# Graph attention weights from logarithms of edge counts, with the sums of one tile split around the turning of the next

## What was changed

Instead of a mask, ScalarE takes the logarithm of the counts (with 2^-126 added) once for each tile, and VectorE makes the logarithm of a zero count hugely negative in one pass. The extreme over a tile subtracts the logarithm from the score, so that the exponential already holds the count. The counts are no longer turned, and the turned exponentials are only copied out of PSUM, by ScalarE. The out-degrees come from 25 products of the counts with ones. The sums of heads 0 and 1 of a tile stand ahead of the turning of the next tile, those of heads 2 and 3 behind it. Each tile has its own score buffers. In the last ten chunks of the count ScalarE makes the source one-hots of all ten, not of five. The work of VectorE is put in another order, so that half of the scores of tile 2 come after the maxima of tile 1. The score is no longer negated. In the lists below the parts that only declare buffers and semaphores are left out.

```diff
+SCALAR_LAST = (0, 2, 4, 6, 8)
...
-SPARE = 2
+SPARE = 4
 EARLY = 3
-FAR = 1e30
+FAR = 1e29
+TINY = 2.0 ** -126
+STEEP = 1e28
...
-            nc.gpsimd.tensor_single_scalar(dst_leak[:], g.score_dst[:], -LEAK, ALU.mult).then_inc(leaked, 1)
+            nc.gpsimd.tensor_single_scalar(dst_leak[:], g.score_dst[:], LEAK, ALU.mult).then_inc(leaked, 1)
...
-                        one_hots(group, i * UNROLL + (j + 1), src=j not in SCALAR_HOT or (group, i) == (0, 0))
+                        one_hots(group, i * UNROLL + (j + 1), src=(j not in SCALAR_HOT or (group, i) == (0, 0)) and (group, i) != (GROUPS - 1, BODIES - 1))
...
-            def negated_scores(t):
-
-                nth = (0, 1, 3, 2, 4).index(t)
-                for h in range(GH):
+            def leaky_scores(t, heads=range(GH)):
+
+                for h in heads:
                     if t == 0:
                         dve.wait_ge(rows_in[h], 16)
-                    dve.wait_ge(scaled, GH * nth + h + 1)
-                    to = level[t % 4][h]
-                    own.add(nc.vector.scalar_tensor_tensor(to, src_rows[:, h], g.score_dst[:, t, h:h + 1], to, ALU.subtract, ALU.min))
+                    dve.wait_ge(scaled, GH * t + h + 1)
+                    to = level[t][h]
+                    own.add(nc.vector.scalar_tensor_tensor(to, src_rows[:, h], g.score_dst[:, t, h:h + 1], to, ALU.add, ALU.max))
+
+            def far_away(t):
+
+                dve.wait_ge(logs_ready, t + 1)
+                own.add(nc.vector.scalar_tensor_tensor(logs[:, t], logs[:, t], STEEP, logs[:, t], ALU.mult, ALU.min))
 
             def maxima(t):
 
-                dve.wait_ge(mask_ready, t + 1)
                 own.settle()
                 for h in range(GH):
-                    to = level[t % 4][h]
-                    nc.vector.tensor_tensor_reduce(to, to, mask[:, t % 2], 1.0, FAR, ALU.add, ALU.min, nearest[:, t, h:h + 1]).then_inc(maxed, 1)
-
...
-            def weigh(t):
-
-                dve.wait_ge(edges_turned, t + 1)
-                for h in range(GH):
-                    dve.wait_ge(turned, GH * t + h + 1)
-                    nc.vector.tensor_tensor(weightT[:, t % 2, h, 0:4], cnt[h][0:R, 0:4 * R].rearrange("p (s j) -> p s j", s=4),
-                                            edgesT[:, t % 2, 0:4, 0:R], ALU.mult).then_inc(used, 1)
-                dve.wait_ge(tails_mm, t + 1)
-                nc.vector.tensor_tensor(weightT[:, t % 2, :, 4], cnt[4][0:R, 0:GH * R].rearrange("p (h j) -> p h j", h=GH),
-                                        edgesT[:, t % 2, 4:5, 0:R].to_broadcast([R, GH, R]), ALU.mult).then_inc(tails, 1)
+                    to = level[t][h]
+                    nc.vector.tensor_tensor_reduce(to, to, logs[:, t], -1.0, FAR, ALU.add, ALU.min, nearest[:, t, h:h + 1]).then_inc(maxed, 1)
 
             def finish(t):
                 dve.wait_ge(agg_mm, t + 1)
                 b = t % 2
-                sums = (aux[0] if t < T - 1 else aux[2])[0:R, 0:AGG_END].rearrange("p (h o) -> p h o", h=GH)
+                sums = aux[t % 2 * 2][0:R, 0:AGG_END].rearrange("p (h o) -> p h o", h=GH)
...
-            for t in (0, 1, 3):
-                negated_scores(t)
-            last_counts(0)
-            last_counts(1)
-            negated_scores(2)
+            leaky_scores(0)
+            leaky_scores(1)
+            leaky_scores(2, (0, 1))
             for t in range(T):
+                last_counts(t)
+            for t in range(2):
+                far_away(t)
                 maxima(t)
-                if t + 2 < T:
-                    last_counts(t + 2)
-                if t >= 1:
-                    weigh(t - 1)
-                if t >= 2:
-                    finish(t - 2)
-                if t == 3:
-                    negated_scores(t + 1)
-                    standard(t - 3)
-                    standard(t - 2)
-            weigh(T - 1)
+            leaky_scores(2, (2, 3))
+            far_away(2)
+            maxima(2)
+            leaky_scores(3)
+            far_away(3)
+            maxima(3)
+            finish(0)
+            leaky_scores(4)
+            far_away(4)
+            finish(1)
+            maxima(4)
+            finish(2)
+            standard(0)
+            standard(1)
+            dve.wait_ge(deg_made, 1)
+            nc.vector.tensor_reduce(g.deg[:], out_edges[:].rearrange("p t s -> p s t"), AX.X, ALU.add)
             finish(T - 2)
             split_early_low(dve, nc, g, entry)
             first_weight_low(dve, nc.vector, g, entry, g.first_w, 0)
-            dve.wait_ge(out_counted, T)
-            nc.vector.tensor_reduce(g.deg[:], out_edges[:].rearrange("p t s -> p s t"), AX.X, ALU.add)
...
+            source_hots(4, (2,), SCALAR_LAST, 1)
 
             def levels(t):
 
-                if t >= 4:
-                    act.wait_ge(tails_mm, t - 3)
                 for h in range(GH):
                     if t == 0:
                         act.wait_ge(rows_in[h], 16)
-                    nc.scalar.activation(level[t % 4][h], src_rows[:, h], ACT.Identity, bias=dst_leak[:, t, h:h + 1],
+                    nc.scalar.activation(level[t][h], src_rows[:, h], ACT.Identity, bias=dst_leak[:, t, h:h + 1],
                                          scale=LEAK).then_inc(scaled, 1)
 
-            def no_edge(t):
+            def log_counts(t):
                 act.wait_ge(edges_ready, t + 1)
-                if t >= 2:
-                    act.wait_ge(maxed, GH * (t - 1))
-                nc.scalar.activation(mask[:, t % 2], g.edges[:, t, 0:N], ACT.Relu, bias=far[:], scale=-FAR).then_inc(mask_ready, 1)
-
-            def turn_edges(t):
-                act.wait_ge(edges_mm, t + 1)
-                if t >= 2:
-                    act.wait_ge(tails, t - 1)
-                nc.scalar.copy(edgesT[:, t % 2, 0:4], aux[2][0:R, 0:4 * (R + 1)].rearrange("p (s j) -> p s j", s=4))
-                nc.scalar.copy(edgesT[:, t % 2, 4], aux[1][0:R, 0:R + 1]).then_inc(edges_turned, 1)
-                act.wait_ge(edges_turned, t + 1)
-                nc.scalar.copy(out_edges[:, t], edgesT[:, t % 2, :, R]).then_inc(out_counted, 1)
+                nc.scalar.activation(logs[:, t], g.edges[:, t, 0:N], ACT.Ln, bias=tiny[:]).then_inc(logs_ready, 1)
 
             def exponentials(t):
                 for h in range(GH):
                     act.wait_ge(maxed, GH * t + h + 1)
-                    to = level[t % 4][h]
+                    to = level[t][h]
                     nc.scalar.activation(to, to, ACT.Exp, bias=nearest[:, t, h:h + 1], scale=-1.0).then_inc(weighted, 1)
 
+            def weights(t):
+                if t >= 2:
+                    act.wait_ge(agg_mm, t - 1)
+                for h in range(GH):
+                    act.wait_ge(turned, GH * t + h + 1)
+                    nc.scalar.copy(weightT[:, t % 2, h, 0:4], cnt[h][0:R, 0:4 * R].rearrange("p (s j) -> p s j", s=4)).then_inc(used, 1)
+                act.wait_ge(tails_mm, t + 1)
+                nc.scalar.copy(weightT[:, t % 2, :, 4], cnt[4][0:R, 0:GH * R].rearrange("p (h j) -> p h j", h=GH)).then_inc(tails, 1)
+
+            nc.scalar.activation(den[0:R, 0, 0:1], g.ones[0:R, 0:1], ACT.Ln)
             act.wait_ge(leaked, 1)
-            for t in (0, 1, 3):
+            for t in range(3):
                 levels(t)
             unload(4)
-            act.wait_ge(base, 1)
-            levels(2)
-            no_edge(0)
             for t in range(T):
+                log_counts(t)
+            for t in range(T):
+                exponentials(t)
                 if t == 0:
-                    no_edge(1)
-                exponentials(t)
-                turn_edges(t)
-                if 1 <= t < T - 1:
-                    no_edge(t + 1)
-                    if t == 2:
-                        levels(t + 2)
+                    act.wait_ge(deg_mm, 1)
+                    nc.scalar.copy(out_edges[:], aux[1][0:R, 0:T * T].rearrange("p (t s) -> p t s", t=T)).then_inc(deg_made, 1)
+                weights(t)
+                if 1 <= t < 3:
+                    levels(t + 2)
+
+            def standard(t):
+                scalar_standardize(act, nc, g, g.x1, g.xn, t, tile_rstd, entry.xn)
+
+            standard(EARLY - 1)
             act.wait_ge(g.first_w_in, 48)
             first_weights_high(act, nc, g, entry, g.first_w)
...
+                        if j in SCALAR_LAST and (group, i) == (GROUPS - 1, BODIES - 1):
+                            pe.wait_ge(src_hot, (BODIES * GROUPS - 1) * PER_BODY + SCALAR_LAST.index(j) + 2)
...
-            def edges_to_sources(t):
+            def degrees(t):
                 pe.wait_ge(edges_ready, t + 1)
-                if t:
-                    pe.wait_ge(edges_turned, t)
-                    for _ in range(SPARE):
-                        nc.tensor.matmul(aux[1][0:R, BANK - P:BANK], g.ones[0:R, 0:R], g.ones[0:R, :], start=True, stop=True)
                 for s in range(T):
```

(103 more changed lines are left out.)

## The program it belongs to

```python
h = jnp.einsum('nf,hfo->nho', x, W)                  # 4 heads of 64
e_s = jnp.einsum('nho,ho->nh', h, a_src)
e_d = jnp.einsum('nho,ho->nh', h, a_dst)
scores = jax.nn.leaky_relu(e_s[edge_src] + e_d[edge_dst], 0.2)   # 20000 edges
m = jax.ops.segment_max(scores, edge_dst, num_segments=N)
ex = jnp.exp(scores - m[edge_dst])
denom = jax.ops.segment_sum(ex, edge_dst, num_segments=N)
alpha = ex / jnp.maximum(denom[edge_dst], 1e-09)
agg = jax.ops.segment_sum(alpha[:, :, None] * h[edge_src], edge_dst, num_segments=N)
return jax.nn.relu(agg).reshape(N, H * F_OUT)
```

## Where the time went without the edit

| what | us |
|---|---|
| median of 3 executions | 687.93 (687.43 to 688.19) |
| the profiled execution: its time, its span | 688.27, 686.5 |
| busy in the whole span: TensorE, VectorE, ScalarE | 658.4, 513.1, 379.5 |
| VectorE and ScalarE busy from 140 to 145 us | 5.00 and 3.04 of 5.00 |
| VectorE and ScalarE busy from 145 to 150 us | 5.00 and 2.08 of 5.00 |
| VectorE and ScalarE busy from 160 to 165 us | 5.00 and 0.49 of 5.00 |
| TensorE busy, granted clock, 125 to 130 us | 1.12 of 5.00, 0.86 |
| TensorE busy, granted clock, 130 to 135 us | 1.74 of 5.00, 0.50 |
| TensorE busy, granted clock, 135 to 140 us | 5.00 of 5.00, 0.61 |
| TensorE busy, granted clock, 140 to 145 us | 4.49 of 5.00, 1.00 |

### Its profile

How to read it: one execution, slowest core, us unless ns; L and a number is a source line. 1 busy time by engine, 2 the same in 40 slices (tenths; PEclk the granted TensorE clock), 3 DMA queues, 4 the chain that set the end, 5 groups by cost and what they waited for, 6 DMA issues and landing times.

```text
span 686.5 us, 12884 instructions
## 1 busy us (share of the span) xinstructions
PE 658.4 (96%) x4762; PEld 636.3 (93%) x4762; DVE 513.1 (75%) x1068; ACT 379.5 (55%) x648; POOL 111.4 (16%) x132
## 2 busy tenths in 40 slices
PE   8999999599999999899999999999999999999996
PEld 8999999598899998799999999999999889988996
DVE  7999999999676654878888898787746533758563
ACT  7967775775356567366555555565403242365551
POOL 1013021011143336200000000000003043123320
PEclk9999999799999999999999999999999999999998
DMA  4100002000073210211111121110017100042101
GB/s 133 29 1 1 1 1 75 0 1 1 2 232 95 76 31 1 70 32 39 49 45 36 39 54 38 46 53 30 2 36 210 46 9 1 1 123 62 47 0 38
DMA packets 32267, 30.66 MB, mean 45 GB/s; under 512 B 5057, under 2 KB 30328, under 8 KB 32227
## 3 DMA queue, kind: packets, MB, share of 16 engines
q1 hardware_dynamic: 32227, 30.13, 14.9%
HBM read 29.47 MB, written 0.65 MB: 44 GB/s over the span
## 4 chain that ended last, share of the span: by engine, by line
PE 45%; DVE 10%; issue 9%; POOL 4%; ACT 3%; DMA 1%; DVEq 0%; SPq 0%; POOLq 0%; ACTq 0%
PE g_fm L137 16%; PE g_rt L137 10%; PE g_fm L1439 4%; PE g_rt L2220 4%; PE g_rt L1454 3%; PE g_fm L2195 3%; DVE heads_phi_k_lo L1688 2%; POOL g_w_lo L116 2%; POOL ffn_w_lo L116 1%; PE g_aux L1862 1%; DVE heads_q_sum L1627 1%; DVE heads_q_half L1630 1%; DVE heads_phi_k_hi L1686 1%; DVE heads_qT_lo L116 1%; DMA ffn_raw<-in_L_ffn_Wo 1%
## 5 line engine op out<-in xcount | busy, mean ns | idle before, releaser
L798 PE MATMUL g_fm<-count_src_space,count_dst_space 125*125 125x313 bf16 x640 | 107.7, 297 | 0.3 <-DVE count_src_space L494 0.2
L116 DVE TENSOR_TENSOR ffn_hid_lo<-ffn_hid,ffn_hid_hi 128x628 fp32r<-128x628 f32 x56 | 51.3, 919 | 54.8 <-ACT ffn_hid L1367 54.8
L798 PEld LDWEIGHTS g_fm<-count_src_space,count_dst_space 125*125 125x125 bf16 x640 | 85.7, 136 | 1.4 <-DVE count_src_space L494 0.8
L491 DVE TENSOR_SCALAR count_dst_space<-count_node_no,count_dst_f 125x626 bf16<-125x626 f16 x160 | 54.4, 377 | 0.1
L798 PE MATMUL g_rt<-count_src_space,count_dst_space 125*125 125x313 bf16 x160 | 47.6, 297 | 0.0
L1367 ACT ACTIVATE ffn_hid_hi<-g_fm,g_affine 128x628 fp32r<-128x628 f32 x32 | 28.0, 875 | 30.5 <-PE g_fm L1439 26.7
L677 ACT ACTIVATE count_src_space<-count_away,count_field,count_neg_field 125x314 bf16<-125x314 f16 x70 | 39.2, 638 | 0.0
L2005 POOL MEMSET g_edges<- 128x6 f32 x1 | 0.1, 104 | 225.9 <-DVE layer_att L1739 225.9
L116 POOL TENSOR_TENSOR ffn_w_lo<-ffn_raw,ffn_w_hi 128x512 fp32r<-128x512 f32 x19 | 25.7, 1354 | 51.7 <-DVE ffn_w_hi L1196 51.7
L669 ACT ACTIVATE count_away<-count_node_no,count_neg_column 125x314 f16<-125x314 f16 x70 | 32.9, 550 | 0.3
L494 DVE TENSOR_SCALAR count_src_space<-count_node_no,count_column,count_field 125x314 bf16<-125x314 f16 x90 | 32.2, 357 | 0.0
(11 more groups left out here) (463 smaller groups left out, 1922.1 us busy)
## 6 DMA issues: line engine op xcount, KB each, us to landing
first_w<-in_L_ffn_expert_w SPq DMA_DIRECT2D x9, 256.0 KB, 4.4
ffn_raw<-in_L_ffn_expert_w SPq DMA_DIRECT2D x9, 256.0 KB, 3.0
first_w<-in_L_ffn_W SPq DMA_DIRECT2D x8, 256.0 KB, 3.7
ffn_raw<-in_L_ffn_W SPq DMA_DIRECT2D x8, 256.0 KB, 2.8
first_head_raw<-in_L_mix_Wk SPq DMA_DIRECT2D x8, 256.0 KB, 2.8
first_head_raw<-in_L_mix_Wq SPq DMA_DIRECT2D x8, 256.0 KB, 2.8
first_head_raw<-in_L_mix_Wv SPq DMA_DIRECT2D x8, 256.0 KB
first_head_raw<-in_L_mix_Wo SPq DMA_DIRECT2D x8, 256.0 KB, 2.7
```

The source lines that it names most:

```text
L116: return engine.tensor_tensor(lo[at], whole[at], hi[at].bitcast(F32), ALU.subtract)
L491: ins = nc.vector.tensor_scalar(hot_dst[:, i, :], node_no[:], dst_f[:, c:c + 1], None, ALU.is_equal)
L798: mm = nc.tensor.matmul(cnt[t][0:R, 0:LO], hot_dst[:, i, t * R:(t + 1) * R], hot_src[:, i, 0:LO], start=first, stop=last)
```

## A guess before measuring

VectorE was taken to bound the attention before, ScalarE and TensorE after; three cycles of about 6.7 us and two of 8, less overlap, end the sums some 8 us earlier: 687.9 - 8 = 680.0 us, 8 in 10 between 676.5 and 684.0.

## Measured

Faster: a run takes 1.3% less time than it did.

The changed kernel takes 678.87 us (median of 4, 678.57 to 678.97) where the kernel before takes 687.88 us (median of 4, 687.43 to 688.19): a ratio of 0.9869, with a 95% interval of 0.9852 to 0.9886, or 9.0 us less. The profiled execution has a span of 677.2 us, before 686.5 us.

The account below looks back on a forecast made before the run.

Parts of the forecast that it names:

- VectorE as the one bound: Attention before the change: VectorE hardly idle from 140 to 165 us, ScalarE busy about half; last tile's summing ends at 179.93 us.
- 15.5 us less and 4.0 us more: VectorE over five tiles: products of 2.42 + 0.67 us per tile go, one extra pass of 0.80 us per tile comes.
- ScalarE and TensorE as the limits after the change: Attention: the saving isn't kept whole; ScalarE needs at most 6.1 us per tile, TensorE 6.5 us at full clock.
- 8 had been said: Attention: two cycles stretched to 8 us by ScalarE's scaling for later tiles, beside three of about 6.7 us.
- The start of the cycles: Attention: first maxima near 130 us instead of 132.9, first exponentials end near 134, weights of tile 0 copied near 137.
- The end: End of attention: last sums at 171 to 173 us, some 8 us before 179.93.
- the last cycle: Attention's end: one of three cycles of about 6.7 us, less what overlaps at the end.
- All that follows keeps its length: After the attention: nothing changes length, so the kernel's end moves as much, 687.9 - 8 = 680.
- The way to the other side: TensorE's clock, idle after the count, held at 0.50 for two tiles: 2 x 6.5 us more, 693 us; slower had 0.05.
- The part of the ten chunks: Ten chunks of the count: VectorE makes five one-hots less, about 1.4 us.

## Review

### Why the prediction was right, and what it left out

The forecast was 680.0 us, and the kernel takes 678.87 us where the one before takes 687.88 us. The attention, which is where the change acts, ends 9.02 us earlier by the mark of the experts' first product (179.91 to 170.89 us).

**The main cause is two engines together, and the order of their work.** Before, VectorE set the pace: behind its first extremes at 132.88 us it waits for another engine only at 175.00 us. But TensorE was full right behind it, all 5.00 us of each 5.00 from 145 to 165 us, and its sums of tiles 0, 1 and 2 begin 8.07 and 8.08 us apart. Two of these stretches before (stretch, length, then busy us and count of TensorE, weight loads, VectorE, ScalarE, GpSimd, then granted clock, DMA share, GB/s):

```profile
145.00:150.00 5.00, 5.00 (x48) 5.00 (x47) 5.00 (x12) 2.08 (x3) 0.00 (x0) 1.00 0.00 0
...
160.00:165.00 5.00, 5.00 (x49) 5.00 (x48) 5.00 (x9) 0.49 (x1) 2.20 (x2) 1.00 0.00 0
```

The change takes 2.93 us of product for each tile off VectorE, and the turning of the counts with its spare products, about 1.6 us for a tile, off TensorE. Three steps show what arrives at the first product of the experts:

- With the product alone taken off VectorE in the kernel before, and the copies given to ScalarE, it came 2.16 us earlier (177.75 us). VectorE then waited up to 5.47 us for TensorE's sums, and TensorE had no gap behind the beginning of the first.
- With the whole change but the sums of tiles 0 to 3 in one piece, it came another 4.78 us earlier (172.97 us). Of these, 1.88 us lie between the first sums and the mark (33.89 us in the one, 32.01 us in the other), where TensorE no longer turns counts, and 2.90 us ahead of the first sums (143.86 and 140.96 us).
- With the sums split it came the last 2.08 us earlier (170.89 us).

With TensorE's old work alone put back into the changed kernel, it came 3.44 us later, some 0.5 us of them by a lower clock at the start of that run, and the cycle was 8.08 us again where it is 6.60 to 8.02 us. With the copies given back to VectorE the changed kernel took 696.38 us, a part of that by the clock, which fell to 0.50 to 0.58 in three places. So neither relief is worth 9 us without the other.

**VectorE as the one bound.** The prediction began with "VectorE bounds the attention before" and counted 15.5 us less and 4.0 us more on it. The durations were right (the extra pass took 0.80 us), and VectorE did set the pace, but the statement was half of the truth: TensorE left it no room, and the product alone brought 2.16 us. The forecast still came out right because it took ScalarE and TensorE as the limits after the change, and the cycle was priced by TensorE's own rows without the turning of counts: 6.5 to 6.7 us for a tile, and 6.60 and 6.55 us were measured where ScalarE had nothing to scale, 7.60 and 8.02 where 8 had been said.

**The start of the cycles.** First extremes near 130 us and the weights of tile 0 near 137 us were forecast; 130.17 and 136.83 us were measured. The first sums begin 143.91 - 137.02 = 6.89 us earlier. Most of that is the split, which puts half of the sums of tile 0 ahead of the turning of tile 1: with the sums in one piece again they began at 140.96 us, 2.95 us earlier than before, and the mark came 2.08 us later. The rest goes mostly with the first extremes, which come 2.71 us earlier. That is not because all counts are decoded ahead of them: three more tiles of counts cost 2.4 us there, and the extra pass 0.8 us. But six scores fewer stand ahead of them, two of tile 2 and four of tile 3, which is about 4.8 us at 3.20 us for four, and up to 0.9 us comes from the one-hots that ScalarE makes. This adding up is an estimate from the rows of VectorE; no run tried the new order alone.

**The end.** The last sums were to end at 171 to 173 us, 8 us earlier, from 137 us and five cycles less an overlap; they end at 170.92 us, 9.0 us earlier, and the first product stands at 170.89 us. The term that was a little too large is the last cycle, put at 6.7 us less what overlaps: the mark follows the beginning of the last tile's sums by 5.10 us, since no further tile of exponentials is turned among them.

**All that follows keeps its length.** That step failed, and the failure cancelled. In the first products of the experts, while the DMA engines are full, the granted clock falls in both kernels; after the change it stays low longer (it is 0.86 in the next 5.00 us). Busy times by stretch, before and then after:

```profile
189.90:194.90 5.00, 5.00 (x26) 5.00 (x26) 3.26 (x7) 2.33 (x4) 1.43 (x2) 0.66 0.96 279
```
```profile
180.90:185.90 5.00, 5.00 (x21) 5.00 (x22) 3.73 (x7) 1.65 (x3) 1.27 (x1) 0.50 1.00 305
```

Ahead of these products, at 187.78 us before and 178.96 us after, the lead is 8.82 us. Behind them, where the same product stood at 198.85 us before, it stands at 191.56 us after: only 7.29 of the 9.02 us are left. The lead stays between 7.1 and 7.5 us until the last stage, where the kernel before loses clock and the changed one less: the last accumulation of VectorE is at 680.75 us before and at 671.69 us after, 9.06 us apart. The granted clock of these last stretches, before and after:

```profile
670.00:686.50 16.50, 10.71 (x64) 9.71 (x62) 5.57 (x10) 2.92 (x4) 0.00 (x0) 0.85 0.12 40
```
```profile
662.70:677.20 14.50, 8.95 (x63) 7.95 (x61) 5.57 (x10) 2.92 (x4) 0.00 (x0) 0.94 0.14 45
```

So the total agrees with the attention's gain partly by luck: 1.5 us went in the one stretch and 1.6 us came back in the other, both where the clock differs. Full DMA engines alone do not bring the clock down: with the sums in one piece, and with TensorE's old work put back, it stayed at 1.00 in the same products at a DMA share of 0.95 to 1.06. Why it falls when it does in these two places, no run here tells.

**The way to the other side** was TensorE's clock, which was to idle after the count as before and might be held at the half for two tiles, 13 us. In the changed kernel the products for the out-degrees fill the gap, and the clock is 1.00 from 125 to 171 us. When they were left out the clock did fall to 0.50 from 130 to 135 us, and the mark moved by 0.10 us; TensorE had waited 2.13 us for exponentials there. The danger itself is real where TensorE waits within the cycles: with the copies on VectorE the clock fell to 0.50 to 0.58 in three places.

The part of the ten chunks, whose source one-hots all go to ScalarE, was not tried by itself. The trace bounds it: five one-hots of 0.27 us are 1.4 us of VectorE, and VectorE then waits 0.50 us for the last counts, so that about 0.9 us at most can have reached the first extremes.

### What to carry to other kernels

When one engine is full for a stretch, look whether a second one is full in the same stretch before pricing a relief: the relief of the first arrives only as far as the second one's own pace. Here a share of 5.00 of 5.00 stood in the same row for VectorE and for TensorE, and taking the work off the first alone brought 2.2 us of 9.0. Look also at what stands ahead of the first step in each engine's program: what came ahead of the first sums (2.90 us) and the split of the sums (2.08 us) made up about half of the gain. Work that two engines spend on bringing a second operand into place can go away on both, if the operand can be folded into an earlier step: here a logarithm of the counts added ahead of the exponential replaced a turning on TensorE and a product on VectorE.

### What the runs showed of the hardware

- Besides the load of ScalarE's tables at the start of both kernels, two more appear after the change, one of 1.28 us ahead of the logarithms, with a wait of 0.91 us soon behind it, and one of 1.28 us between logarithms and exponentials. The second ends at 131.57 us, while the first extreme is there at 130.99 us: it holds the first exponential back by about 0.6 us. The Trainium skill, "ScalarE: Activation LUTs", section "Table sets: the hidden batching unit", says that one set holds both functions, so that one load is enough; the trace shows two. Its section "What ACT_TABLE_LOAD costs" gives 1283 ns for the load and 1380 ns of drain more; the trace agrees with the first figure (1.28 us), and shows no drain, since the load begins 0.01 us after the last logarithm and the exponentials begin 0.02 us after the load.
- ScalarE copied 500 columns out of PSUM faster than VectorE did: four such copies in a row took 1.99 us on the one (in the changed kernel) and 2.43 us on the other (with the copies given back to VectorE).
- A wait within TensorE's cycle cost more than its length: with the copies on VectorE 20 products of a sum took 4.43 us after a wait of 3.14 us, at a granted clock of 0.50 to 0.58, and 2.35 us at 1.00.
